# Batch 0 of an attention and mixture-of-experts kernel: Gram products tile by tile, another Gram-to-mixing chain, and other places for token groups 1 to 3

## The edit

- Batch 0's Gram products wait for each normalised tile of 128 tokens (`xn_tile`), and no longer for a whole group of four.
- The chain from the Gram matrix to M goes by halves: each half of 256 columns has a PSUM bank of its own, a copy of its own on ScalarE (`m_halves`) and a semaphore step of its own, and the next product starts on the first half. M's low part and the first mixing products go by halves too.
- `m_pick` replaces the copy of the dots to SBUF and `m_diag`: VectorE multiplies the dots straight from PSUM by the head mask and reduces 256 to 32 values in each row. The diagonal, the sum over it, the matmul that spreads it over rows (now with the head mask as weights, 32 columns instead of 256) and the subtraction act on these 32 values. The softmax's division is merged with the spreading to 128 columns. All four batches take this chain.
- The number of clock-keeping matmuls after the chain's products changes.
- The steps of groups 1 to 3 of batch 0, but for their first ones, get later places, and so do the routing, the sends and the first reload of h.

```diff
...
         sD = hr[:, 0, KC * P:2 * KC * P].rearrange("p (k j) -> p k j", k=KC)
+        sQ = hr[:, 1, 0:KC * DH]
         lc = sb("lc", [P, KC, DH])
...
         second = sb("second", [P, E, ST])
+        own16 = second[:, :, :].rearrange("p e s -> p (e s)")[:, 0:DH]
         filled = sb("filled", [P, E])
...
         xn_ok = sem("xn_ok")
+        xn_tile = sem("xn_tile")
         xhi_ok = sem("xhi_ok")
...
         H_LOADS = 16 * (GB - 1)
-        MA, MP, MD = 6, 6, 5
+        MA, MP, MD, MC = 8, 9, 6, 8
         PIECES = 6
...
         T_STEPS = (("x_turned", (13, 16, 18, 20)), ("x_keep", (16, 18, 21, 23)), ("x_low", (17, 19, 22, 24)))
-        M_STEPS = ("m_gram", "m_turn", "m_cross", "m_sym", "m_times_wqk", "m_keep_t", "m_dots", "m_keep_s", "m_diag", "m_rowdiag",
+        M_STEPS = ("m_gram", "m_turn", "m_cross", "m_sym", "m_times_wqk", "m_keep_t", "m_dots", "m_pick", "m_rowdiag",
                    "m_logits", "m_exp", "m_softmax", "m_times_wo", "m_keep_n", "m_times_wv", "m_high", "m_low")
...
                       ("x_turned", (14, 14, 14, 15)), ("x_keep", (16, 18, 24, 26)), ("x_low", (19, 20, 34, 34)))
-        M_FIRST_AT = (20, 22, 22, 23, 24, 25, 26, 27, 28, 30, 31, 32, 33, 34, 35, 36, 36, 37)
-        M_AT_PLACES = (None, (0, 1, 2, 2, 3, 3, 4, 4, 5, 6, 6, 7, 8, 9, 9, 10, 10, 11),
-                       (0, 1, 2, 2, 3, 3, 4, 4, 5, 6, 6, 9, 10, 11, 11, 12, 12, 13),
-                       (0, 1, 2, 2, 3, 3, 4, 4, 5, 6, 6, 7, 8, 9, 9, 10, 10, 11))
+        M_FIRST_AT = (20, 22, 22, 23, 24, 25, 26, 28, 30, 31, 32, 33, 34, 35, 36, 36, 37)
+        M_AT_PLACES = (None, (0, 1, 2, 2, 3, 3, 4, 5, 6, 6, 7, 8, 9, 9, 10, 10, 11),
+                       (0, 1, 2, 2, 3, 3, 4, 5, 6, 6, 9, 10, 11, 11, 12, 12, 13),
+                       (0, 1, 2, 2, 3, 3, 4, 5, 6, 6, 7, 8, 9, 9, 10, 10, 11))
         O_STEPS = (("o_mix", 0), ("o_stats", 1), ("o_norm", 3), ("o_apply", 3), ("o_add", 5), ("u_stats", 7),
...
         for q, places in enumerate(((-14, -13, -12, -12, -11, -10, -8, -7, -6, 1, 2),
-                                    (-13, -4, -3, -3, -1, 0, 2, 4, 5, 7, 8),
-                                    (-9, 0, 2, 2, 4, 6, 8, 9, 10, 12, 13),
-                                    (5, 7, 9, 9, 11, 12, 14, 15, 16, 18, 19))):
+                                    (-13, -4, 0, 0, 1, 3, 5, 7, 8, 10, 11),
+                                    (-9, 6, 8, 8, 9, 11, 13, 15, 16, 18, 19),
+                                    (10, 14, 16, 16, 17, 19, 21, 23, 24, 26, 27))):
             put(0, 0, q, zip(O_NAMES, places))
         put(0, 0, 0, [("h_first", -5)])
-        put_routing(0, 0, ((8, 8, 11, 11, 12), (21, 23, 26, 27, 28)), (13, 21, 29, 37), 2)
+        put_routing(0, 0, ((12, 14, 17, 18, 20), (28, 29, 31, 32, 33)), (21, 29, 37, 45), 2)
...
                 for place in range(2 * FM):
-                    if place == (6 if n == 0 else 2) and j < GB - 1 and n + 1 < FIRST:
+                    if place == (10 if n == 0 else 2) and j < GB - 1 and n + 1 < FIRST:
                         load_h(b, j + 1)
...
-            def keep_s(b, q):
-                act_e.wait_ge(lg_ps, OPEN + b * GB)
-                act_e.wait_ge(h_out, OPEN + b * H_LOADS)
-                m_step(hr[:, 0, 0:KC * P], bank[6][:, 0:KC * P], m_pe, 3)(b, q)
+            def m_halves(dst, banks, ready, order):
+                def step(b, q):
+                    for n, k in enumerate(order):
+                        act_e.wait_ge(m_pe, b * MP + ready + n)
+                        s.activation(dst[:, k, :], bank[banks[k]][:, 0:D], ACT.Copy).then_inc(m_act, 1)
+                return step
...
-            tflat = flat4(tsb)
             steps = {"x_high": x_high, "x_keep": x_keep, "m_gram": m_gram,
-                     "m_keep_t": m_step(tflat, bank[4][:, :], m_pe, 2), "m_keep_s": keep_s,
+                     "m_keep_t": m_halves(tsb, (5, 4), 2, (1, 0)),
                      "m_exp": m_step(lc[:, :, :], lc[:, :, :], m_dve, 3, ACT.Exp),
-                     "m_keep_n": m_step(tflat, bank[6][:, :], m_pe, 5),
-                     "m_high": m_step(m_hi[:, :, :].rearrange("p k d -> p (k d)"), bank[4][:, :], m_pe, 6),
+                     "m_keep_n": m_halves(tsb, (6, 5), 6, (0, 1)),
+                     "m_high": m_halves(m_hi, (4, 5), 8, (0, 1)),
                      "o_apply": o_apply, "u_turn0": u_keep(0), "u_turn1": u_keep(1)}
...
             def x_gram(b, q):
-                if b == 0:
-                    pe.wait_ge(xn_ok, OPEN + (q + 1))
-                else:
+                if b > 0:
                     pe.wait_ge(xlo_ok, OPEN + (b - 1) * GB + (q + 1))
...
                 for t in range(GT):
+                    if b == 0 and t < GT - 1:
+                        pe.wait_ge(xn_tile, q * (GT - 1) + t + 1)
+                    elif b == 0:
+                        pe.wait_ge(xn_ok, OPEN + (q + 1))
                     for k in range(KC):
...
                 if b > 0:
-                    pe.wait_ge(m_chain, b * 9 + 1)
+                    pe.wait_ge(m_chain, b * MC + 1)
                 o = 0 if b == 0 else D
...
                     for k in range(KC):
-                        ins = t_.matmul(bank[4][:, c * D:(c + 1) * D], gf[:, k, c * P:(c + 1) * P], wqk[:, k, :],
+                        ins = t_.matmul(bank[5 - c][:, 0:D], gf[:, k, c * P:(c + 1) * P], wqk[:, k, :],
                                         start=(k == 0), stop=(k == KC - 1))
-                ins.then_inc(m_pe, 1)
+                    ins.then_inc(m_pe, 1)
             def m_dots(b, q):
-                pe.wait_ge(m_act, OPEN + b * MA + 2)
-                for c in range(KC):
-                    for k in range(KC):
+                for n, k in enumerate((1, 0)):
+                    pe.wait_ge(m_act, OPEN + b * MA + 2 + n)
+                    for c in range(KC):
                         ins = t_.matmul(bank[6][:, c * P:(c + 1) * P], wqk[:, k, c * P:(c + 1) * P],
-                                        tsb[:, k, c * P:(c + 1) * P], start=(k == 0), stop=(k == KC - 1))
+                                        tsb[:, k, c * P:(c + 1) * P], start=(k == 1 and c == 0), stop=(k == 0),
+                                        skip_group_check=True)
                 ins.then_inc(m_pe, 1)
...
                 pe.wait_ge(m_dve, b * MD + 2)
-                t_.matmul(bank[5][:, 0:KC * P], ones[:, :], hr[:, 0, KC * P:2 * KC * P],
+                t_.matmul(bank[5][:, 0:KC * DH], headmask[:, :, :].rearrange("p h e -> p (h e)"), sQ,
                           start=True, stop=True).then_inc(m_pe, 1)
...
                 for c in range(KC):
-                    ins = t_.matmul(bank[6][:, c * D:(c + 1) * D], sD[:, c, :], wo[:, c, :], start=True, stop=True)
-                ins.then_inc(m_pe, 1)
+                    t_.matmul(bank[6 - c][:, 0:D], sD[:, c, :], wo[:, c, :], start=True,
+                              stop=True).then_inc(m_pe, 1)
             def m_times_wv(b, q):
-                pe.wait_ge(m_act, OPEN + b * MA + 5)
                 pe.wait_ge(wvT_ok, 1)
...
                     for k in range(KC):
-                        ins = t_.matmul(bank[4][:, c * D:(c + 1) * D], wvT[:, k, c * P:(c + 1) * P], tsb[:, k, :],
+                        if c == 0:
+                            pe.wait_ge(m_act, OPEN + b * MA + 5 + k)
+                        ins = t_.matmul(bank[4 + c][:, 0:D], wvT[:, k, c * P:(c + 1) * P], tsb[:, k, :],
                                         start=(k == 0), stop=(k == KC - 1))
-                ins.then_inc(m_pe, 1)
+                    ins.then_inc(m_pe, 1)
             def o_mix(b, q):
-                if q == 0:
-                    pe.wait_ge(m_dve, b * MD + MD)
                 pe.wait_ge(xtlo_ok, b * GB + (q + 1))
...
                     for k in range(KC):
+                        if q == 0 and t == 0:
+                            pe.wait_ge(m_dve, b * MD + 5 + k)
                         ins = three(o, xT_hi[:, k, cols], xT_lo[:, k, cols], m_hi[:, k, :], m_lo[:, k, :],
...
             opening_steps = dict(steps)
-            for name, n in (("m_times_wqk", {(0, 0): 5}), ("m_dots", {(0, 0): 10}), ("m_rowdiag", {(0, 0): 60}),
-                            ("m_times_wo", {(0, 0): 5}), ("m_times_wv", {(0, 0): 12}), ("o_mix", {(0, 1): 25, (0, 2): 35}),
+            for name, n in (("m_times_wqk", {(0, 0): 3}), ("m_dots", {(0, 0): 18}), ("m_rowdiag", {(0, 0): 40}),
+                            ("m_times_wo", {(0, 0): 3}), ("m_times_wv", {(0, 0): 6}), ("o_mix", {(0, 1): 25, (0, 2): 35}),
                             ("u_turn1", {(0, 0): 36})):
...
                                           ALU.subtract, ALU.mult)
+                    if b == 0 and t < GT - 1:
+                        ins.then_inc(xn_tile, 1)
                 ins.then_inc(xn_ok, 1)
...
-            M_AT = {"turn": 0, "logits": 1, "softmax": 6}
-            M_STEPS = 9
+            M_AT = {"turn": 0, "pick": 1, "logits": 3, "softmax": 6}
+            M_STEPS = MC
             gflat = flat4(gf)
...
```

(69 more changed lines are left out.)

## The program it belongs to

```python
def attn(x, Wqk, Wv, Wo, tau):                 # x already layer-normed
    qk = transpose(x @ Wqk).reshape(Bb, H, DH, Nn)      # H = 16 heads, DH = 16
    v  = transpose(x @ Wv ).reshape(Bb, H, DH, Nn)
    dot = einsum('bhdn,bhen->bhde', qk, qk)
    q2 = sum(qk * qk, axis=-1)                          # the diagonal of dot
    logits = (2.0 * dot - q2[..., :, None] - q2[..., None, :]) / sqrt(Nn) * tau
    attn = softmax(logits, axis=-1)
    w = einsum('bhde,bhen->bhdn', attn, v)
    return transpose(w.reshape(Bb, Dd, Nn)) @ Wo

x = x + layernorm(attn(layernorm(x), Wqk, Wv, Wo, tau))
x = x + layernorm(ffn(layernorm(x), ...))  # layernorm, router, top 2 of 7 experts with a capacity, and a shared expert
```

## Where the time went without the edit

| what | value |
|---|---|
| time, median of 3 runs | 1108.58 us (1108.31 to 1108.83) |
| the profiled execution's own time | 1110.1 us |
| its span in the trace | 1108.3 us, 19549 instructions |
| PE busy (matmul) | 1055.9 us, 95% |
| DVE busy | 659.7 us, 60% |
| ACT busy | 503.3 us, 45% |
| POOL busy | 390.0 us, 35% |
| chain that ended last, by engine | PE 78%, DVE 10%, POOL 4%, issue 4%, ACT 3%, DMA 1% |

### One profiled run, no edit

The page is one execution under the profiler, slowest core; times in us unless marked ns, Lnnn a source line. Parts: engine busy times, 40 slices in busy tenths (PEclk is TensorE's granted clock), DMA queues, the critical chain, the costliest instruction groups (busy, mean ns, idle before and its releaser), DMA issues.

```text
span 1108.3 us, 19549 instructions
## 1 busy us (share of the span) xinstructions
PE 1055.9 (95%) x6885; PEld 960.7 (87%) x6885; DVE 659.7 (60%) x1717; ACT 503.3 (45%) x887; POOL 390.0 (35%) x347
## 2 busy tenths in 40 slices
PE   6888999999999999999999999999999999999994
PEld 5866888888888888888887889999999999999873
DVE  7757764577854668863677433645455454636585
ACT  3333444344354344443353334545545463545395
POOL 3013570112660112560105741434444333311385
PEclk9989999999999999999999999999999999999997
DMA  8131560043350123470124214515253342324689
GB/s 280 68 114 68 173 197 23 38 143 124 125 200 20 63 110 128 139 248 20 57 108 170 101 61 143 147 27 144 49 129 76 95 105 63 84 65 115 238 197 205
DMA packets 47230, 129.15 MB, mean 117 GB/s; under 512 B 10277, under 2 KB 17577, under 8 KB 47153
## 3 DMA queue, kind: packets, MB, share of 16 engines
q1 hardware_dynamic: 28656, 92.83, 24.7%
q0 software_dynamic: 18496, 35.35, 13.7%
HBM read 73.72 MB, written 54.40 MB: 116 GB/s over the span
## 4 chain that ended last, share of the span: by engine, by line
PE 78%; DVE 10%; POOL 4%; issue 4%; ACT 3%; DMA 1%; DVEq 0%; POOLq 0%; ACTq 0%; SPq 0%
PE bank L1116 24%; PE bank L1118 23%; PE bank L1117 23%; PE bank L1133 2%; POOL out_dram L891 2%; POOL sb_t_scale L896 1%; DVE sb_act L1704 1%; DVE sb_act_lo L1680 1%; ACT sb_ln_o L948 1%; PE bank L1238 1%; DVE sb_stX L1403 1%; DVE sb_st L1403 1%; PE bank L1291 1%; PE bank L1163 1%; PE bank L1191 1%
## 5 line engine op out<-in xcount | busy, mean ns | idle before, releaser
L1704 DVE TENSOR_TENSOR sb_act<-bank,sb_act 128x512 f32<-128x512 f32 (+2 forms) x240 | 148.6, 619 | 359.6 <-PE bank L1118 334.2
L1116 PE MATMUL bank<-sb_h_hi,sb_wup_lo 128*128 128x512 f32 (+2 forms) x960 | 355.1, 370 | 3.7 <-ACT sb_act L1045 3.2
L1118 PE MATMUL bank<-sb_h_hi,sb_wup_hi 128*128 128x512 f32 (+2 forms) x960 | 350.7, 365 | 0.0
L1117 PE MATMUL bank<-sb_h_lo,sb_wup_hi 128*128 128x512 f32 (+2 forms) x960 | 350.5, 365 | 0.0
L1045 ACT ACTIVATE sb_act<-bank 128x512 f32<-128x512 f32 (+2 forms) x240 | 129.8, 541 | 396.3 <-PE bank L1118 318.7
L1116 PE MATMUL bank<-sb_wdn_hi,sb_act_lo 128*128 128x256 f32 (+1 forms) x848 | 248.2, 293 | 13.8 <-DVE sb_act_lo L1680 10.9
L1117 PE MATMUL bank<-sb_wdn_lo,sb_act_hi 128*128 128x256 f32 (+1 forms) x848 | 240.2, 283 | 0.0
L1118 PE MATMUL bank<-sb_wdn_hi,sb_act_hi 128*128 128x256 f32 (+1 forms) x848 | 240.2, 283 | 0.0
L1116 PEld LDWEIGHTS bank<-sb_h_hi,sb_wup_lo 128*128 128x128 f32 x960 | 181.2, 189 | 24.4 <-ACT sb_act L1045 3.1
L1118 PEld LDWEIGHTS bank<-sb_h_hi,sb_wup_hi 128*128 128x128 f32 x960 | 181.1, 189 | 22.8
L1117 PEld LDWEIGHTS bank<-sb_h_lo,sb_wup_hi 128*128 128x128 f32 x960 | 181.4, 189 | 17.4
(11 more groups left out here) (258 smaller groups left out, 1243.0 us busy)
## 6 DMA issues: line engine op xcount, KB each, us to landing
sb_xin<-in_L_ffn_W_dram SPq DMA_DIRECT2D x28, 512.0 KB, 4.1
sb_x<-in_L_attn_x_dram SPq DMA_DIRECT2D x16, 512.0 KB, 3.8
out_dram<-sb_x SPq DMA_DIRECT2D x16, 512.0 KB, 3.6
sb_xin<-in_L_attn_x_dram SPq DMA_DIRECT2D x14, 512.0 KB, 4.4
sb_xin<-in_x_turned_dram SPq DMA_DIRECT2D x14, 512.0 KB, 4.3
y_scratch<-sb_ysb SPq DMA_DIRECT2D x14, 512.0 KB, 3.7
sb_xn<-in_L_ffn_W_dram SPq DMA_DIRECT2D x14, 512.0 KB, 4.6
hT_scratch<-sb_hr SPq DMA_DIRECT2D x12, 512.0 KB
```

Of the source, the lines that this page charges most:

```text
L1116: t_.matmul(o, a_lo, b_hi, start=start, stop=False, skip_group_check=True)
L1117: t_.matmul(o, a_hi, b_lo, start=False, stop=False, skip_group_check=True)
L1118: return t_.matmul(o, a_hi, b_hi, start=False, stop=stop, skip_group_check=True)
L1704: v.tensor_tensor(act[:, m % 2, 0:c.w], bank[(4 if c.wide and m % 2 else 0) + 1][:, 0:c.w], act[:, m % 2, 0:c.w], ALU.mult).then_inc(act_o ...
```

## Timing with the edit

The edit saved 1.5% of the run time.

| | before | after |
|---|---|---|
| time, median of 5 runs | 1108.31 us (1107.77 to 1108.83) | 1091.83 us (1090.41 to 1092.14) |
| ratio, with its 95% interval | | 0.9849 (0.9835 to 0.9862) |
| the profiled execution's span | 1108.3 us | 1090.4 us |

A forecast was written before the change was run, and what follows sets the result against it. TensorE, busy 95% of the span, was taken to wait on a serial chain from Gram matrix to first up product where the change acts. 3.6 + 6 - 1.5, about 8 us, plus 0.7 gave 1099.8 us, between 1095 and 1105.5.

The forecast's parts named there:

- by halves: Batch 0's chain: hand-overs by halves save about 0.3 us at each of four copies and the low part, 1.3 us counted.
- The later places: First chunk: two TensorE waits and the clock loss mostly go, 5 to 7 us, with 1.5 us given back later.
- Batch 0's chain: From Gram to mixing: about 3.8 us saved, mixing near 34.3 instead of 38.05 us, first up product 3 to 3.8 earlier.
- two or three waits of 0.46 us for a whole group: Batch 0's later Gram groups: waiting by tile removes two or three waits of about 0.46 us, say 0.9 us.
- the shorter head step and the merged division: Batch 0's chain: dropped dots copy and full-width passes save some 1.2 us, the single division 0.37 us.
- The chains of batches 1 to 3: Chains of the later batches: 0.7 us more counted.
- the waits of 2.83 us for the silu and 2.61 us for act_lo: TensorE in the first chunk: these waits on ScalarE and VectorE should mostly go; with the clock loss, 5 to 7 us.
- gave 1.5 back: Later places, where VectorE is loaded with batch 1's steps: the moved work costs 1.5 us.
- The clock in chunk 0: Granted clock 0.79 over 60 to 68 us costs about 1.5 us of slower matmuls, which should mostly go.
- The rival of the prediction: Late h reload and postponed steps meeting batch 1's: repeated 3 to 5 us waits, near 1112 us; slower given 0.05.

## Afterwards

### Why the prediction had the direction right and the size wrong

"Chunk n" is again the stretch from one finished chunk of the shared expert to the next, chunk 0 starting at the first up product.

**The main cause.** The 16.5 us are the sum of two parts that add up. The later places alone took the kernel from 1108.09 to 1100.00 us: TensorE's idle time in chunks 0 and 1 fell from 10.2 to 4.0 us, and its matmuls there took 2.9 us less. The shorter chain alone took it to 1100.00 us as well: in that trace the first up product came 2.8 us earlier, and the chunks that hold the chains of batches 1 and 3 were 1.6 and 3.1 us shorter. 8.1 + 8.1 = 16.2. The forecast gave 4.3 us to the chain (3.6 for batch 0 and 0.7 for the others) and 4.5 to the places, and was short by 3.8 and 3.6 us.

**Batch 0's chain: right in the sum, not in its terms.** The prediction had the first up product 3 to 3.8 us earlier; it came at 50.10 instead of 53.87 us, 3.8. The first transposition of the chain came 1.0 us earlier (21.72 against 22.75), for which 0.9 was forecast, by two or three waits of 0.46 us for a whole group that would go. Only one of the two such waits went, the other stands in the kernel after too (0.46 us at 15.74 us); the rest is that the first Gram products started earlier and ran faster in this trace, which is luck. With the shorter chain alone, and the same Gram code, it came only 0.3 us earlier, as the first Gram products ran slowly. With every hand-over made whole again the stretch from there to the first up product took 30.0 us, against 28.4 with halves and 31.1 before: 1.6 us by halves and 1.1 by the shorter head step and the merged division. The forecast had 1.3 and about 1.6, and these two errors nearly cancel. The mixing started 4.3 us earlier (33.77 against 38.05), of which 0.5 was lost again on the way to the first up product.

**The chains of batches 1 to 3: the step that failed first.** The prediction counted 0.7 us for them, without a reason; in the traces they gave about 4 us, 1.6 in batch 1, 3.15 in batch 3 and at best nothing in batch 2. Batch 1's chain is in the chunk that fell from 46.08 to 44.44 us, batch 3's in the one that fell from 44.50 to 41.35. The wait that shows it is the one ahead of the Wo product of batch 3 (kernel before, then kernel after):

```profile
503.83 1.13 PE L1183 MATMUL bank<-sb_wvo,sb_hr 128*128 128x256 f32 x4 [1.85 <-DVE sb_hr L1505]
```
```profile
488.43 1.13 PE L1190 MATMUL bank<-sb_wvo,sb_hr 128*128 128x256 f32 x4 [0.46 <-DVE sb_hr L1518]
```

1.85 us for the softmax became 0.46, and in batch 1 1.86 became 0.46. The way to this product leads over ScalarE and VectorE, in the timelines of the two (kernel before, then after):

```profile
496.00 0.69 DVE L1704 TENSOR_TENSOR sb_act<-bank,sb_act 128x512 f32<-128x512 f32 x1 [0.64 <-PE bank L1118]
...
499.30 0.23 ACT L927 ACTIVATE sb_lc<-sb_lc 128x32 f32<-128x32 f32 x1 [2.35 <-DVE sb_lc L1492]
...
499.94 1.28 ACT L1045 ACT_TABLE_LOAD   x1 [0.40 <-DVE sb_act_lo L1680]
501.23 0.60 ACT L1045 ACTIVATE sb_act<-bank 128x512 f32<-128x512 f32 x1
```
```profile
482.20 0.69 DVE L1718 TENSOR_TENSOR sb_act<-bank,sb_act 128x512 f32<-128x512 f32 x1 [1.27 <-PE bank L1122]
...
484.18 0.23 ACT L930 ACTIVATE sb_lc<-sb_lc 128x32 f32<-128x32 f32 x1 [1.02 <-DVE sb_lc L1508]
...
486.11 0.60 ACT L1049 ACTIVATE sb_act<-bank 128x512 f32<-128x512 f32 x1
```

"Act" is the product of a silu with the other half of the up step, and act_lo its low part. After the chunk's act VectorE makes the logits, and the exponential waits for them. The next silu stands behind the exponential in ScalarE's stream and behind a load of ScalarE's function table (1.28 us in both kernels), the next act behind the silu, and the rest of the softmax behind that act. From the first act to the Wo product it takes 503.83 - 496.00 = 7.8 us before and 488.43 - 482.20 = 6.2 after, the 1.6 us of the chunk. From act to exponential it is 3.3 and 2.0 us, and behind the exponential the merged division saves the other 0.3 us: the passes over 256 values stand in `m_pick` now, ahead of the product that spreads the diagonal, and the steps behind it work on 32. In a laced chain it matters where a pass stands, and not only that it is shorter. With every consumer of the new chain made to wait for both halves, these chunks took 44.36 and 41.34 us, so the halves have no part in it. Of batch 3's 3.15 us half is the clock: behind the wait the granted clock fell in the kernel before. It did not in the kernel before with small matmuls put in two of TensorE's waits in chunk 0, whose chain and whose wait here are the same (the stretch behind the wait in the kernel before, then the other's wait and the stretch around it).

```profile
505.00:512.49 7.49, 7.49 (x33) 6.33 (x33) 0.97 (x2) 2.31 (x5) 0.00 (x0) 0.78 0.00 1
```
```profile
502.68 1.13 PE L1183 MATMUL bank<-sb_wvo,sb_hr 128*128 128x256 f32 x4 [1.86 <-DVE sb_hr L1512]
...
500.00:510.00 10.00, 8.14 (x45) 7.05 (x45) 3.61 (x10) 3.71 (x8) 0.00 (x0) 1.00 0.00 1
```

With the old chain this chunk took 44.5 us in three traces and 42.9 in two; with the new chain 41.34 to 41.36 in three. So 1.6 us are the chain, as in batch 1, and about 1.6 more come in those executions whose clock falls. The Trainium skill, TensorE: Matmul & The Clock Gate, section "What's actually happening", says that one and the same kernel had 6, 11 or 14 slow matmuls at its start in different runs. These traces show a like spread in mid kernel: a wait of 1.85 us was followed by a clock of 0.78 in one, and a wait of 1.86 us by a clock of 1.00 in another. Batch 2 gained nothing (chunks 3 to 8 together 0.7 us longer).

**The later places: the second step that failed, by its size.** The prediction took the waits of 2.83 us for the silu and 2.61 us for act_lo and 1.5 us of slow clock as the prize, 6 us, and gave 1.5 back. With the places alone chunk 0 lost 63.24 - 51.50 = 11.7 us and chunk 1 gave back 2.7. TensorE's idle time in chunk 0 was 63.24 - 53.38 = 9.9 us and became 51.50 - 48.91 = 2.6, one wait for act_lo late in the chunk. The prediction left out 4.3 us of waits, two for the normalised tiles of groups 2 and 3 and one for act_lo, which stood in the same timeline of the kernel before:

```profile
88.53 0.66 PE L1238 MATMUL bank<-sb_ident,sb_rows 128*128 128x128 f32 x4 [1.63 <-DVE sb_rows L1578]
103.33 0.39 PE L1116 MATMUL bank<-sb_wdn_hi,sb_act_lo 128*128 128x256 f32 x1 [0.89 <-DVE sb_act_lo L1680]
106.80 0.66 PE L1238 MATMUL bank<-sb_ident,sb_early 128*128 128x128 f32 x4 [1.78 <-DVE sb_early L1578]
```

**What made the waits.** It was the order of VectorE's stream, not one blocked instruction and not the clock. The kernel before, VectorE from 59.8 us:

```profile
59.81 1.22 DVE L1550 TENSOR_TENSOR sb_x<-sb_ln_o,sb_x 128x1024 f32<-128x1024 f32 x1 [2.00 <-ACT sb_ln_o L948]
60.95 0.68 DVE L1704 TENSOR_TENSOR sb_act<-bank,sb_act 128x512 f32<-128x512 f32 x1
61.55 1.40 DVE L1403 BATCH_NORM_STATS2 sb_st<-sb_x 128x6 f32<-128x256 f32 x4
...
63.58 1.42 DVE L1403 BATCH_NORM_STATS2 sb_stB<-bank 128x6 f32<-128x256 f32 x4
...
65.64 0.69 DVE L1704 TENSOR_TENSOR sb_act<-bank,sb_act 128x512 f32<-128x512 f32 x1
...
66.48 1.34 DVE L1574 TENSOR_SCALAR sb_rows<-sb_x,sb_mv,sb_rstd 128x256 f32<-128x256 f32 x4
```

From the first act to the second it is 4.7 us (60.95 to 65.64), with the statistics of two groups between them, and TensorE's next products wait for these acts. The kernel after, the same work:

```profile
57.19 0.68 DVE L1718 TENSOR_TENSOR sb_act<-bank,sb_act 128x512 f32<-128x512 f32 x1
...
58.59 1.40 DVE L1411 BATCH_NORM_STATS2 sb_st<-sb_x 128x6 f32<-128x256 f32 x4
...
60.63 0.69 DVE L1718 TENSOR_TENSOR sb_act<-bank,sb_act 128x512 f32<-128x512 f32 x1
61.24 0.68 DVE L1694 TENSOR_TENSOR sb_act_lo<-sb_act,sb_act_hi 128x512 fp32r<-128x512 f32 x1
...
63.94 0.69 DVE L1718 TENSOR_TENSOR sb_act<-bank,sb_act 128x512 f32<-128x512 f32 x1 [0.63 <-PE bank L1122]
64.55 1.41 DVE L1411 BATCH_NORM_STATS2 sb_stB<-bank 128x6 f32<-128x256 f32 x4
```

Now one group pass stands between two acts, TensorE has a product in hand while it runs, and it is busy for all 8 us from 60 to 68. Moving only group 1's o_apply behind the first silu gave nothing (1108.70 against 1109.06 us): the wait of 2.83 us turned into one of 3.94 us for VectorE. With everything later except that o_apply the kernel took 1102.62 us, 6.4 us less. VectorE and TensorE with only that o_apply moved (TensorE's last product of the second up step, then VectorE's stream):

```profile
60.14 0.40 PE L1118 MATMUL bank<-sb_h_hi,sb_wup_hi 128*128 128x512 f32 x1
...
61.12 1.41 DVE L1403 BATCH_NORM_STATS2 sb_st<-sb_x 128x6 f32<-128x256 f32 x4
...
63.16 1.41 DVE L1403 BATCH_NORM_STATS2 sb_stB<-bank 128x6 f32<-128x256 f32 x4
...
65.22 0.69 DVE L1704 TENSOR_TENSOR sb_act<-bank,sb_act 128x512 f32<-128x512 f32 x1
```

The second act had its inputs at about 60.5 us and started at 65.22. The Trainium skill, TensorE: Matmul & The Clock Gate, section "Architectural detail: the array is 16× 32×32, not 1× 128×128", says that ScalarE and VectorE take their queues strictly first in, first out. These rows agree, with the ready second act standing for 4.7 us behind an addition and the statistics of both groups.

**The clock in chunk 0: a term that should not have been added in full.** The prediction added the slow matmuls of the stretch from 60 to 68 us (1.5 us) to the waits. As a length that was right: from 60.31 us TensorE's first 18 up matmuls are spread over 5.6 us, and over 4.05 us at full clock. A second slow stretch of the kernel before, worth 1.4 us, was left out:

```profile
68.00:76.00 8.00, 5.39 (x32) 5.15 (x32) 3.12 (x4) 5.00 (x9) 0.00 (x0) 0.79 0.20 68
```

But the kernel's time did not gain what the matmuls gained. When TensorE's two longest waits were filled with small matmuls and the clock stayed at 1.00, its own work in chunk 0 became about 3.5 us shorter (53.38 us busy before; 55.99 with the 104 small matmuls, which took 2.63 and 3.51 us). The chunk lost only 1.0 us and the timed runs nothing (ratio 1.0000, 0.9991 to 1.0010), as TensorE then waited 1.63 us for VectorE at another place, and as the small matmuls themselves held it up by some 0.55 us. The other case is the wait late in chunk 0 that the later places leave. With the later places alone the clock fell behind it, and the way from there to the next up product took 3.56 us, against 2.07 in the kernel after, where it stayed at 1.00. Still chunks 0 and 1 together took 95.65 and 95.61 us, as TensorE waited 1.2 us more in the kernel after (idle 5.2 against 4.0 us). A slow clock ahead of a wait is paid out of that wait. How much of the 2.9 us by which the same 585 matmuls of chunks 0 and 1 became shorter with the places alone (94.55 to 91.70 us) is a gain of the clock stays open: two slow stretches went, and one of about 1.5 us came.

**The rival of the prediction** was that group 1's h is reloaded just ahead of its chunk and that the postponed steps meet batch 1's, so that both gains are eaten. The first did happen, on ScalarE of the kernel after:

```profile
76.38 1.06 ACT L1001 ACTIVATE sb_h_hi<-sb_hfull 128x1024 fp32r<-128x1024 f32 x1 [2.37 <-DMA sb_hfull<-hT_scratch]
```

ScalarE stood still for 2.37 us, and TensorE had work enough not to wait in that stretch (busy for all 10 us from 74 to 84). The second is the 2.7 to 2.9 us by which chunk 1 grew, where the forecast had given back 1.5; 1.6 us of it is TensorE work that moved there (41.16 us busy before, 42.78 with the places alone).

### What to carry to other kernels

When steps are laced into the in-order streams of several engines, sum all waits of the bound engine over the whole stretch that is rearranged, not the two longest, and look in the stream of the engine that feeds it for what stands between two of its urgent instructions: most of the gain of spreading was idle time (10.2 to 4.0 us in the first two chunks). A change to a chain that is laced into later stages has to be priced in every one of them from its own wait there. A slow clock that is followed by a wait for another engine should not be added to that wait in full.

### What the runs showed of the hardware

- Idle stretches of like length led to a lower granted clock in some executions and not in others: 1.85 us to 0.78 and 1.86 us to 1.00, 2.58 us to 0.83 and 2.57 us to 1.00. Where it fell behind a chain's wait, the chunk took 1.6 us more (44.5 against 42.9).
- The head mask as weights in place of ones, and 32 columns instead of 256, took the product that spreads the diagonal from 0.70 to 0.41 us, and VectorE's subtraction behind it went from 0.42 to 0.19 us.
- Between the exponential of a laced chain and the next silu ScalarE loaded its function table, 1.28 us each time, and the chunk's next act stood behind that load.
